# First expert products over four PSUM banks, and a reordered handover from the output projection to the routed blocks

## The diff under test

Five things are changed. The first products rotate over banks 0 to 3 and wait for the Silu of product i-4; the second products rotate over banks 4 and 5 alone. The statistics of the second normalisation are taken column by column, each right behind its residual addition. At the end of Wo, the slot numbers and records of tile 6 are made ahead of the gating of tile 7, and the Sigmoids of the last tiles move behind other ScalarE work. Records have places for four tiles in place of two, with a semaphore for each. The last two weight chunks of block 0 are issued ahead of the wait for the records rather than behind it.

```diff
     def rec_row(tt, k):
-        o = MAPW * (2 * (tt % 2) + k)
+        o = MAPW * (2 * (tt % 4) + k)
...
-        E.wait_ge(map_sent[0], 16 * NTT)
-        E.wait_ge(map_sent[1], 16 * NTT)
-        E.dma_start(out=mrec[:, 0:2], in_=smap[0:CAP, 0:2]).then_inc(map0_in_s, 16)
         load_chunk(6)
         load_chunk(7)
+        for i in range(4):
+            E.wait_ge(map_sent[i], 64)
+        E.dma_start(out=mrec[:, 0:2], in_=smap[0:CAP, 0:2]).then_inc(map0_in_s, 16)
...
                 E.wait_ge(wo_done, s + 1)
                 xs_ = x_tile(tt)[:, 512 * c:512 * c + 512]
-                op = E.tensor_add(xs_, bank(s % 4), xs_)
-                op.then_inc(x2_ready, 1)
+                E.tensor_add(xs_, bank(s % 4), xs_).then_inc(x2_ready, 1)
+                E.wait_ge(x2_ready, s + 1)
+                op = E.bn_stats(stats[:, 6 * c:6 * c + 6], xs_)
+            then_wait(op)
...
-            if tt >= 2:
-                E.wait_ge(map_sent[tt % 2], 32 * (tt // 2))
+            if tt >= 4:
+                E.wait_ge(map_sent[tt % 4], 32)
...
-            layer_norm(n, x_tile(tt), xn2_slot(tt))
+            normalise(n, x_tile(tt), xn2_slot(tt))
...
+        records(NTT - 2)
         gating(NTT - 1)
-        records(NTT - 2)
         records(NTT - 1)
...
-                E.tensor_scalar(y_slot(b)[:, 512 * c:512 * c + 512], bank(2 + i % 4),
+                E.tensor_scalar(y_slot(b)[:, 512 * c:512 * c + 512], bank(4 + i % 2),
...
             std(KV_NTT + tt)
-            if tt >= 1:
+            if 1 <= tt < NTT - 2:
                 first_gate(tt - 1)
+        first_gate(NTT - 3)
         own_transposed_out(NTT - 1)
+        first_gate(NTT - 2)
         first_gate(NTT - 1)
...
-                E.activation(hT(b, ht), bank((NHT * b + ht) % 2)[:, 0:128], AF.Silu,
+                E.activation(hT(b, ht), bank((NHT * b + ht) % 4)[:, 0:128], AF.Silu,
...
         transposes(KV_NTT + NTT - 1, xn2_slot(NTT - 1))
+        prefix(NTT - 2)
         scores(NTT - 1)
-        prefix(NTT - 2)
         prefix(NTT - 1)
...
-                    if i >= 2:
-                        E.wait_ge(h_out, i - 1)
+                    if i >= 4:
+                        E.wait_ge(h_out, i - 3)
                     for dt in range(NDT):
-                        op = E.matmul(bank(i % 2)[:, 0:128],
+                        op = E.matmul(bank(i % 4)[:, 0:128],
...
-                if i >= 4:
-                    E.wait_ge(y_out, i - 3)
-                E.matmul(bank(2 + i % 4), expert_row(b),
+                if i >= 2:
+                    E.wait_ge(y_out, i - 1)
+                E.matmul(bank(4 + i % 2), expert_row(b),
```

More of the change, by code:

```diff
@@ L314, in build_nc @@
     xn2_stored = [sem("xn2_stored0"), sem("xn2_stored1")]
-    map_sent = [sem("map_sent0"), sem("map_sent1")]
+    map_sent = [sem("map_sent%d" % i) for i in range(4)]
     map_in = [sem("map_in%d" % i) for i in range(4)]
@@ L448, in gpsimd_program @@
                     in_=rec_row(tt, k), in_offset=None
-                    ).then_inc(map_sent[tt % 2], 16)
+                    ).then_inc(map_sent[tt % 4], 16)
             if tt + 4 < NTT:
@@ L521, in layer_norm, with normalise @@
             then_wait(op)
+            normalise(n, src, dst)
+        def normalise(n, src, dst):
             E.bn_aggr(stats[:, 24:26], stats[:, 0:24]).then_inc(var_ready, 1)
@@ L1031, in tensor_program @@
                 i = 4 * b + c
-                if i >= 4:
-                    E.wait_ge(y_out, i - 3)
-                E.matmul(bank(2 + i % 4), expert_row(b),
+                if i >= 2:
+                    E.wait_ge(y_out, i - 1)
+                E.matmul(bank(4 + i % 2), expert_row(b),
                          b2_sb[:, 512 * c:512 * c + 512], start=True, stop=False)
                 for ht in range(NHT):
-                    op = E.matmul(bank(2 + i % 4), hT(b, ht),
+                    op = E.matmul(bank(4 + i % 2), hT(b, ht),
                                   w[:, 512 * ht:512 * ht + 512],
```

## The computation

```python
x = hidden_states                                  # 1 x 8192 x 2048, fp32
x = x + attn(layernorm(x))                         # linear attention, relu features
x = x + ffn(layernorm(x))

def attn(h):                                       # 32 heads of 64
    q, k, v = relu(h @ Wq), relu(h @ Wk), h @ Wv
    kv = einsum('bhsd,bhse->bhde', k, v)
    out = einsum('bhsd,bhde->bhse', q, kv)
    out = out / clip(einsum('bhsd,bhd->bhs', q, k.sum(axis=2)), 1e-6, None)
    return out @ Wo + bo

def ffn(x):                                        # 8 experts, 2 of them for each token
    scores = x @ gate_w.T + gate_b + bias
    top_scores, top_idx = top_k(scores, 2)
    comb = sum(one_hot(top_idx, 8) * softmax(top_scores)[..., None], axis=1)
    h = silu(einsum('td,ehd->teh', x, w1) + b1)    # 1408 wide
    y = einsum('teh,edh->ted', h, w2) + b2
    return einsum('ted,te->td', y, comb)
```

## The kernel as it stood

| what | value |
|---|---|
| time, median of 3 runs (lowest to highest) | 2880.4 us (2871.9 to 2889.17) |
| the profiled execution's own time | 2891.29 us |
| its span, on the slowest core (core 1) | 2889.7 us |
| spans of cores 0 to 3 | 2883.5, 2889.7, 2860.7, 2872.5 us |
| spans of cores 4 to 7 | 2839.3, 2843.5, 2842.6, 2831.6 us |
| mean granted TensorE clock, median of either die | 0.977 |
| TensorE busy, share of the span | 93% |
| first products (L1020): busy, then idle ahead of them | 255.6 us, 67.8 us |
| second products (L1037): busy | 234.4 us |
| Silu (L815), 253 of them | 367 ns each |

### Its profile

One profiled execution on the slowest core, in us unless ns is written; L12 is line 12 of the kernel. 1 busy time (PEld: TensorE's weight loads), 2 busy tenths in 40 slices (PEclk: granted clock), 3 DMA queues, 4 the chain that ended last, 5 costly groups with the idle time before them and its releaser, 6 DMA issues.

```text
span 2889.7 us, 42950 instructions; the slowest of 8 cores (2831.6 to 2889.7 us)
## 1 busy us (share of the span) xinstructions
PE 2686.7 (93%) x17348; PEld 1417.6 (49%) x17348; DVE 748.0 (26%) x1532; ACT 431.5 (15%) x763; POOL 351.6 (12%) x354
## 2 busy tenths in 40 slices
PE   3999999989999999999999999999998588888888
PEld 1444444434444444444444444444544456556555
DVE  3323232222232323222232323112246111111111
ACT  0111111001111111111011111101213212122221
POOL 0000000000000000000000000000033344434442
PEclk8899999999999999999999999999999799999999
DMA  9965746955756656646657554095065368858630
GB/s 197 184 94 80 117 67 99 145 95 86 111 86 91 95 93 90 103 72 106 93 81 109 96 77 70 15 147 102 16 207 165 106 193 261 267 160 296 192 68 4
DMA packets 56166, 341.85 MB, mean 118 GB/s; under 512 B 26190, under 2 KB 26446, under 8 KB 29782
## 3 DMA queue, kind: packets, MB, share of 16 engines
q0 software_dynamic: 40144, 232.97, 46.9%
q1 hardware_dynamic: 15830, 106.14, 12.6%
HBM read 611.17 MB, written 135.27 MB: 258 GB/s over the span
## 4 chain that ended last, share of the span: by engine, by line
PE 91%; DMA 5%; issue 1%; DVE 1%; ACT 1%; another core or an unknown queue 1%; POOLq 0%; POOL 0%; DVEq 0%; ACTq 0%; SPq 0%
PE PS L836 61%; PE PS L1020 9%; PE PS L1037 7%; PE PS L944 4%; PE PS L898 4%; DMA ARENA<-xkv 2%; PE PS L848 2%; DMA ARENA<-w2b,ARENA 2%; PE PS L825 1%; PE PS L830 1%; PE PS L1034 1%; ACT ARENA L815 1%; DVE stats L520 0%; PE PS L1002 0%
## 5 line engine op out<-in xcount | busy, mean ns | idle before, releaser
L836 PE MATMUL PS<-ARENA 128*128 128x512 bf16 x8192 | 1820.8, 380 | 3.8 <-DVE ARENA L538 3.8
L836 PEld LDWEIGHTS PS<-ARENA 128*128 128x128 bf16 x8192 | 792.8, 98 | 919.0 <-issue 19.0
L583 DVE CAST ARENA<-PS 128x512 bf16<-128x512 f32 x256 | 177.0, 691 | 1172.3 <-PE PS L836 1162.5
L1020 PE MATMUL PS<-ARENA 128*128 128x128 bf16 x4048 | 255.6, 225 | 67.8 <-ACT ARENA L815 57.1
L1020 PEld LDWEIGHTS PS<-ARENA 128*128 128x128 bf16 x4048 | 242.8, 101 | 84.1 <-issue 78.6
L765 ACT ACTIVATE ARENA<-PS 128x512 bf16<-128x512 f32 x256 | 151.3, 593 | 607.3 <-PE PS L836 603.8
L1037 PE MATMUL PS<-ARENA 128*128 128x512 bf16 x1012 | 234.4, 380 | 0.0
L737 DVE TENSOR_SCALAR ARENA<-PS,ARENA 128x512 f32<-128x512 f32 x92 | 69.1, 751 | 533.4 <-PE PS L1037 515.7
L520 DVE BATCH_NORM_STATS2 stats<-ARENA 128x6 f32<-128x512 f32 x288 | 177.4, 678 | 48.2 <-DMA ARENA<-xkv 46.5
L743 ACT ACTIVATE stats<-stats,eps_sb 128x1 f32<-128x1 f32 x72 | 21.2, 294 | 1102.8 <-DVE stats L522 1102.7
L815 ACT ACTIVATE ARENA<-PS,ARENA 128x128 bf16<-128x128 f32 x253 | 89.6, 367 | 465.7 <-PE PS L1020 435.5
(11 more groups left out here) (115 smaller groups left out, 946.2 us busy)
## 6 DMA issues: line engine op xcount, KB each, us to landing
ARENA<-xkv SPq DMA_DIRECT2D x72, 1024.0 KB, 6.3
w2b<-w2g POOLq DMA_DIRECT2D x32, 1408.0 KB, 17.7
w1b<-w1g POOLq DMA_DIRECT2D x24, 1536.0 KB, 16.5
ARENA<-wk POOLq DMA_DIRECT2D x4, 2048.0 KB, 67.9
ARENA<-wv POOLq DMA_DIRECT2D x4, 2048.0 KB, 82.1
w1b<-w1g POOLq DMA_DIRECT2D x8, 1024.0 KB, 13.4
ARENA<-wq POOLq DMA_DIRECT2D x4, 2048.0 KB, 15.6
ARENA<-wo POOLq DMA_DIRECT2D x4, 2048.0 KB, 15.5
```

The source lines that it names most:

```text
L583: E.tensor_copy(v_slot(i)[:, :, 0:128], bank(t).rearrange("p (q e) -> p q e", q=4)).then_inc(v_out, 1)
L836: op = E.matmul(bank(t), lnT(q // 4, dt, 128 * t, 128), w[:, 512 * dt:512 * dt + 512], start=(dt == 0), stop=(dt == NDT - 1))
L1020: op = E.matmul(bank(i % 2)[:, 0:128], w[:, dt, 128 * (ht - h0):128 * (ht - h0) + 128], xgT(b, dt), start=(dt == 0), stop=(dt == NDT - 1))
```

## On the chip

Change in run time: -0.85%.

The changed kernel took 2857.85 us in the median against 2884.78 us of the kernel before, 18 runs each; the ratio is 0.9915, with a 95% interval of 0.9886 to 0.9944, which is 24.5 us of 2884.78 us. The medians also hold executions in which one die or both ran at a lower granted clock, four of the changed kernel's 18; the ratio leaves those out. Of its other 14, eleven took 2844.3 to 2859.6 us and three 2870.8 to 2875.8 us, with cores 0 and 1 behind in two of the three and core 3 in the third. That third is the profiled execution, 2873.65 us by its own time; 7 us of its slowest core lie in the Wo stage (129.2 us there, 121.9 to 122.4 us on the other cores).

What follows compares the result with a forecast made beforehand. It took TensorE as the bound in the routed blocks, stopped on the slow die by the Silu. For the slowest core, 45 us less 17, plus 7, about 35 us, gave 2846 us, 8 times in 10 between 2828 and 2872.

Steps and rivals of the forecast that it cites:

- the sum: Slowest core: 45 us less 17 in the routed blocks, plus 7 at the handover, about 35 us gained, giving 2846 us.
- both parts: Routed blocks: less waiting for the Silu, 45 us less 17; end of Wo: a shorter handover, 7 us.
- Late Silus as the limit of the slow die: Routed blocks, core 1: first products wait 57.1 us for the Silu; four banks were to remove some 45 us.
- the 28 us that the sum left for the stage: Routed blocks, slowest core: 45 us of Silu waits removed, less 17 us given back.
- case for a slower kernel: Routed blocks: products themselves finish late, the wait moves to second products, earlier chunks delay records by 10 us; about 2887 us.
- The weight chunks take part of it back: Routed blocks: core 1, running sooner, meets the weight-chunk waits that core 4 has, costing 15 to 20 us.
- The handover: From Wo to the first products: statistics, ScalarE copies and tile 6 records leave the path; 7 us gained in all.
- The price that was foreseen: Handover: the last two weight chunks, issued earlier, collide with the records' stores instead of the gather of first tokens.
- Two banks for the second products: Routed blocks: should cost nothing, as a second product takes 2.8 us and its eviction 0.75 us.

## Afterwards

### Why the prediction was right, and where its sum was off

The main cause of the gain is that TensorE, with four banks, no longer stops two products behind a Silu: with the banks alone changed the kernel took 0.9940 of its time (0.9895 to 0.9986), about 17 us. The new order at the end of Wo gives the rest: that part alone took 0.9963 (0.9930 to 0.9996), about 11 us; the two intervals overlap. The prediction, 2846 us and faster, had the direction and both parts; the whole came to 0.9915 of the time, 24.5 us, where the sum had 35.

- **Late Silus as the limit of the slow die.** The prediction took the 57.1 us that core 1 waited for the Silu as the thing to win, 45 of it. The wait did go: at most 2.0 us of it is left on any core of die 0. But the time did not always go with it, because TensorE now stopped inside the first products with no wait of the program to explain it. In the one profiled execution of each kernel these stops came to 14.3 and 23.9 us on cores 0 and 1, whose routed stage fell by 30 us (604 and 608 us before, 575 and 579 us after), near the 28 us that the sum left for the stage; and to 46.2 and 46.0 us on cores 2 and 3, whose stage stayed as long as it was (589 and 594 us before, 589 and 593 us after). Core 3 then set the time. (Single executions of a kernel differ in this stage, too: with only the handover changed, cores 0 and 1 were 10 to 15 us shorter there.) This is the mis-sized term: the 45 us were counted as if the slowest core would not meet such stops. Why cores 2 and 3 met more of them in that execution is open; in other executions it was cores 0 and 1 that were behind.
- **Why.** The prediction read "waits for the Silu" as "the Silu is late", and put the other reading, that the products finish late, into its case for a slower kernel. The second reading is the true one. On the late die a product's semaphore followed the start of its last matmul by 0.7 to 0.8 us in the mean before the change, with some over 2 us, against a steady 0.23 us on the other die. With two banks TensorE stopped for the Silu with two products, 32 matmuls, started ahead of the last product told finished; with four it ran on, to 47 matmuls at most, and then stopped with a bank free. So the gain came although the wait was misread, and in so far the agreement of the forecast with the time is luck.
- **What makes them late.** With GpSimd starting no indirect transfers in the routed blocks, the delay was 0.23 us on all eight cores, the dies were equal, and the stage took 505 to 506 us. With the weights alone left out, or the token rows alone left out, one die stayed late; in blocks where next to nothing was moved (2 GB/s) but GpSimd still issued, it was late as well. And in the changed kernel 68 to 75% of the late die's products were over half a microsecond late when GpSimd was starting an indirect transfer beside their last matmul, 3 to 10% when it was not. So it is the issuing, not the traffic, that goes with the late products. It is not enough by itself: the other die's cores issue as much and are punctual.
- **The weight chunks take part of it back.** 15 to 20 us were expected. Where TensorE's stops became short, waits for chunks rose, on core 0 to 25.9 us from some 3 us and on core 1 to 15.0 us from 4.0 us; on core 3, still slow, they are 3.4 us. The size was near for the cores that got faster.
- **The case for a slower kernel.** It had the wait move from the first products to the second. Most of it stayed in the first ones, as stops: the wait for a block's last Silu rose only from 5.3 us on core 1 to 8.9 us on core 3.
- **The handover.** 7 us were expected; 42.3 us became 36.5 us, 5.8 us less in the mean of the cores. On core 3 the token gather fell from 8.87 to 4.28 us; the last weight chunks, which loaded beside it at 349 to 407 GB/s, had landed before it began. The price that was foreseen was paid by the stores of records, 2.26 to 5.09 us on that core.
- **Two banks for the second products.** They were expected to cost nothing; TensorE's waits for their evictions are 0.9 us on core 3 and 4.2 us on core 0, against 0.9 to 2.2 us on the cores that showed any before.

### What to carry to other kernels

When an engine waits for a consumer, ask whether the consumer is slow or was told late: compare the start of the last matmul with the semaphore, and one die with the other, before counting the whole wait as the gain of another buffer. A buffer in front of a late signal is worth the run-ahead that the engine can use, and no more; with products of 384 columns in place of 128 such lateness cost nothing visible, in one run that also gave each product a wider bank. And transfers started by GpSimd beside a stretch of short matmuls can have a price that no transfer time shows: with all of them left out, fetches and traffic with them, the routed stage, 559 to 593 us over the eight cores, took 505 to 506 us, and the late die's excess over the other went to nothing.

### What the runs showed of the hardware

- Products of 16 matmuls of 128 columns were told finished up to 5 us late on four cores of one die, while GpSimd issued indirect transfers; second products of 512 columns in the same stage were not (393 ns in the median on every core). By the spans it was die 0 on two chips and die 1 on another, for the kernel before as for the others (2880 to 2892 us there on cores 4 to 7, 2834 to 2847 us on cores 0 to 3); in one execution, without weight traffic, two cores of the punctual die became late after six or seven of the 23 blocks. Why one die and not the other, and how the issue reaches TensorE, stays open.
- TensorE started up to 47 matmuls, and the weight loads that go with them, beyond the last product told finished. The Trainium skill, "TensorE: Matmul & The Clock Gate" (the table at its head), gives TensorE's queue a depth of 64; matmuls inside a product set no semaphore, so the trace can't say how many of these instructions were still in it.
- The Trainium skill, "DMA: Bandwidth & Descriptors" (Terms), says that GpSimd writes the descriptors of its transfers into SBUF. Whether that write is what delays TensorE was not tried.
